# Cross-attention: high and low parts of q and k stacked on the contraction rows

**Trace summary.** The page is one execution under the profiler, slowest core; times in us unless marked ns, Lnnn a source line. Parts: engine busy times, 40 slices in busy tenths (PEclk is TensorE's granted clock), DMA queues, the critical chain, the costliest instruction groups (busy, mean ns, idle before and its releaser), DMA issues. The chain is left out here.

```text
span 1244.0 us, 20049 instructions
## 1 busy us (share of the span) xinstructions
PE 1063.2 (85%) x6787; PEld 630.9 (51%) x6802; DVE 819.2 (66%) x1768; ACT 675.2 (54%) x1375; POOL 360.3 (29%) x368
## 2 busy tenths in 40 slices
PE   7999999999979999999995788866888873299986
PEld 3564574564654444444442566642555552154464
DVE  3536526536426889998995677753777776999562
ACT  3433424425555888888884478762444434354332
POOL 2323413404310011000100566633455562212120
PEclk9999999999997999999997899986999995599999
DMA  9200000000001000000003100000000001000000
GB/s 359 112 1 0 0 0 0 0 0 1 1 26 52 2 2 1 2 2 2 2 2 107 39 1 2 1 1 1 2 1 2 1 1 34 15 3 26 26 17 17
DMA packets 8614, 26.77 MB, mean 22 GB/s; under 512 B 1488, under 2 KB 2768, under 8 KB 7888
## 3 DMA queue, kind: packets, MB, share of 16 engines
q1 hardware_dynamic: 8384, 25.38, 5.4%
q10 hardware_dynamic: 144, 0.26, 0.1%
HBM read 23.54 MB, written 2.10 MB: 21 GB/s over the span
## 5 line engine op out<-in xcount | busy, mean ns | idle before, releaser
L845 DVE TENSOR_REDUCE b_nmax<-b_sp 128x2 f32<-128x512 f32 x256 | 169.1, 682 | 25.5 <-PE b_sp L683 25.4
L780 ACT ACTIVATE b_pt<-b_tp 128x512 f32<-128x512 f32 x256 | 141.4, 603 | 8.7 <-PE b_tp L705 8.5
L418 ACT COPY a_rot<-a_proj 64x512 f32<-64x512 f32 x80 | 46.6, 582 | 151.1 <-PE a_proj L315 139.7
L509 DVE TENSOR_TENSOR a_t<-a_proj,a_cosT 128x512 f32<-128x512 f32 x80 | 55.0, 688 | 104.6 <-ACT a_rot L419 104.6
L315 PE MATMUL a_proj<-a_xT,a_wq 128*128 (+1 forms) x256 | 119.8, 606 | 3.1 <-DVE a_t L509 3.1
L357 PE MATMUL a_accp<-a_wo,a_og 128*128 128x256 f32 x512 | 116.5, 382 | 0.0
L480 POOL TENSOR_TENSOR a_qr<-a_t 128x512 f32<-128x512 f32 x64 | 81.2, 1268 | 105.2 <-DVE a_t L510 105.2
L357 PEld LDWEIGHTS a_accp<-a_wo,a_og 128*128 128x128 f32 x512 | 96.2, 190 | 23.6 <-issue 11.6
L1103 POOL TENSOR_TENSOR c_h<-c_h 128x512 f32<-128x512 f32 x64 | 79.7, 1266 | 44.6 <-DVE c_h L1103 43.4
L824 POOL TENSOR_TENSOR b_lo<-b_xf,b_hi 128x256 bf16<-128x256 f32 x32 | 21.5, 672 | 220.4 <-ACT b_xf L762 220.3
L683 PE MATMUL b_sp<-b_qks 32*128 32x256 bf16 x512 | 76.3, 275 | 3.7 <-ACT b_qks L771 0.8
(11 more groups left out here) (242 smaller groups left out, 2351.7 us busy)
## 6 DMA issues: line engine op xcount, KB each, us to landing
w_fw<-in_fw SPq DMA_DIRECT2D x1, 3072.0 KB, 18.7
a_wq<-in_wqT SPq DMA_DIRECT2D x4, 512.0 KB, 8.7
a_wo<-in_woT SPq DMA_DIRECT2D x1, 2048.0 KB, 13.6
X<-in_x SPq DMA_DIRECT2D x1, 2048.0 KB, 19.3
b_cs<-in_ctx SPq DMA_DIRECT2D x1, 1920.0 KB, 7.8
e_v<-in_ctxT SPq DMA_DIRECT2D x6, 256.0 KB, 2.7
out<-X SPq DMA_DIRECT2D x3, 512.0 KB, 3.2
f_zq_in<-in_zq_in SPq DMA_DIRECT2D x1, 1408.0 KB, 7.1
```

The lines of the kernel that those rows point to most:

```text
L509: nc.vector.tensor_tensor(t1[:, m % 2, :], proj[n % 3][:, :], cosT[:, :], ALU.mult).then_inc(rope_free, 1)
L780: nc.scalar.activation(pt[:, u % 2, hh, :, :].rearrange("p k n -> p (k n)"), tp[hh % 2][:, :], ACT.Exp, scale=float(DC) ** -0.5).then_inc( ...
L845: nc.vector.tensor_reduce(nmax[:, u % 2, n, :], sp_[n % 2][:, :].rearrange("p (q n) -> p q n", q=QT), AX.X, ALU.max, negate=True).then_inc ...
```

**Old kernel.**

| what | before |
|---|---|
| median time of 3 runs (lowest to highest), us | 1245.01 (1243.86 to 1246.22) |
| the profiled execution: its time / its span, us | 1245.87 / 1244.0 |
| busy in the span, us: TensorE, VectorE, ScalarE, GpSimd | 1063.2, 819.2, 675.2, 360.3 |
| score products of this stage (L683): first and last start, us | 378.0, 657.3 |
| busy from 520 to 590 us: TensorE, VectorE, ScalarE, GpSimd | 65.10, 63.63, 61.26, 7.01 |

**Task.**

```python
x = _layernorm(x + _L0_attn_ref(x, ...))
x = _layernorm(x + _L0_xattn_ref(x, ctx_2048, Wq, bq, Wk, bk, Wv, bv))   # here
x = _layernorm(x + _L0_ffn_ref(x, ...))
...
def _L0_xattn_ref(x1, x2, Wq, bq, Wk, bk, Wv, bv):
    H, D_MODEL, D_HEAD = 8, 64, 8
    ...
    q, k, v = proj(x1t, Wq, bq), proj(x2t, Wk, bk), proj(x2t, Wv, bv)
    scores = jnp.einsum('bhqd,bhkd->bhqk', q, k) / jnp.sqrt(D_HEAD)
    attn = jax.nn.softmax(scores, axis=-1)
    out = jnp.einsum('bhqk,bhkd->bhqd', attn, v)
    ...
```

**Modification.** The two bf16 parts of q and k come to lie in one tensor, 64 rows for the high part of a sequence and the other 64 for its low part. One spreading product over 128 rows then takes the place of two that accumulated. ScalarE casts the high part in two halves of 64 rows, each for its sequence, and GpSimd writes each low part onto the other 64 partitions. The table of the spreading matrices is half as large. The steps of ScalarE, VectorE and TensorE are listed in another order, with other lags for the norm's steps.

```diff
--- before.py
+++ after.py
@@ -566,6 +566,7 @@
 UNITS = 2 * 2 * TILES
 STRIP = P // HALF
 QT = D // P
+DQ = HALF * D // P
 ROW_M, ROW_1, ROW_2, ROW_3 = 0, 8, 16, 24
 
 
@@ -578,7 +579,7 @@
         ("xw_qk", [2, P], f32),
         ("xw_v", [P], f32),
         ("xbias_qk", [3], f32),
-        ("xscatter", [16 * P // 2], f32),
+        ("xscatter", [8 * P // 2], f32),
         ("xbias_v", [1], f32),
         ("xgather", [2, 2, P], f32)))
 
@@ -593,10 +594,10 @@
         sem = lambda n: ctx.enter_context(nc.semaphore("b_" + n))
 
         w_qk, w_v, bias_qk, scatter_w, bias_v, gather = cross.dst
-        scatter = scatter_w[:, :].bitcast(bf16).rearrange("p (k h j n) -> p k h j n", k=2, h=2, j=4)
+        scatter = scatter_w[:, :].bitcast(bf16).rearrange("p (k j n) -> p k j n", k=2, j=4)
         cs = sb("cs", [P, TILES, D])
         xf = sb("xf", [P, 2, 2, D])
-        hi, lo = sb("hi", [P, 2, 2, D], bf16), sb("lo", [P, 2, 2, D], bf16)
+        parts = sb("parts", [P, 2, 2, 2, D], bf16)
         qks = sb("qks", [P, KEPT, 2, D], bf16)
         qm = sb("qm", [P, 2, D], bf16)
         nmax = sb("nmax", [P, 2, HALF, QT])
@@ -623,7 +624,7 @@
         s = {n: sem(n) for n in names}
         block = ctx.enter_context(nc.Block())
         strip = lambda hh: slice(STRIP * hh, STRIP * (hh + 1))
-        LAST_LAG = 19
+        LAST_LAG = 17
         inside = lambda u: 0 <= u < UNITS
         ends = lambda u, period: inside(u) and u % period == period - 1
 
@@ -665,12 +666,11 @@
 
                 if inside(u):
                     t, j = u // 4, u % 4
-                    pe.wait_ge(s["lo_ready"], 2 * (t + 1))
+                    pe.wait_ge(s["lo_ready"], 4 * (t + 1))
                     wait_past(pe, s["qks_ready"], u)
                     for k in range(2):
-                        for h, part in enumerate((hi, lo)):
-                            ins = nc.tensor.matmul(projp[:, k * D:(k + 1) * D], scatter[:, k, h, j, :], part[:, t % 2, k, :],
-                                                   start=(h == 0), stop=(h == 1))
+                        ins = nc.tensor.matmul(projp[:, k * D:(k + 1) * D], scatter[:, k, j, :], parts[:, t % 2, j // 2, k, :],
+                                               start=True, stop=True)
                     ins.then_inc(s["sc_full"], 1)
 
             def scores(u, n):
@@ -737,8 +737,8 @@
                 scores_t(u - 6, 3)
                 spread(u - 3)
                 max_rows(u - 5)
+                scores(u - 4, 2)
                 sum_keys(u - 6)
-                scores(u - 4, 2)
                 scores_t(u - 5, 0)
                 scores_t(u - 5, 1)
                 scores(u - 4, 3)
@@ -758,7 +758,9 @@
                     act.wait_ge(s["px_full"], 2 * t + k + 1)
                     wait_past(act, s["sc_full"], 4 * (t - 1))
                     src = mp[:, D:2 * D]
-                    nc.scalar.activation(hi[:, t % 2, k, :], src, ACT.Identity, bias=bias_qk[:, k:k + 1], scale=1.0)
+                    for par in range(2):
+                        own = slice(S * par, S * (par + 1))
+                        nc.scalar.activation(parts[own, t % 2, par, k, :], src[own, :], ACT.Identity, bias=bias_qk[own, k:k + 1], scale=1.0)
                     nc.scalar.activation(xf[:, t % 2, k, :], src, ACT.Identity, bias=bias_qk[:, k:k + 1], scale=1.0)\
                         .then_inc(s["hi_ready"], 1)
 
@@ -800,14 +802,14 @@
                     ins.then_inc(s["out_read"], 1)
 
             for u in range(UNITS + LAST_LAG):
-                keep_x(u - 1)
                 exp_head(u - 6, 2)
                 exp_head(u - 6, 3)
+                keep_spread(u - 3)
                 keep_output(u - 7)
-                keep_spread(u - 3)
                 keep_sums(u - 6)
                 exp_head(u - 5, 0)
                 exp_head(u - 5, 1)
+                keep_x(u)
 
         @block.gpsimd
         def _(pool):
@@ -816,17 +818,29 @@
             pool.wait_ge(consts, 2)
             nc.gpsimd.memset(vs[:, :, :, :, DC:DC + 1], 1.0).then_inc(consts, 1)
 
+            scaled, lowered = [], []
+
             def low(n):
 
                 t, k = n // 4, n % 4
                 if inside(n) and k < 2:
                     pool.wait_ge(s["hi_ready"], 2 * t + k + 1)
-                    nc.gpsimd.tensor_tensor(lo[:, t % 2, k, :], xf[:, t % 2, k, :], hi[:, t % 2, k, :], ALU.subtract)\
-                        .then_inc(s["lo_ready"], 1)
+                    for par in range(2):
+                        own, other = slice(S * par, S * (par + 1)), slice(S * (1 - par), S * (2 - par))
+                        if n == 0 and par == 0:
+                            pool.wait_ge(consts, 3)
+                        if scaled:
+                            pool.wait_ge(s["rstd_ready"], len(scaled))
+                        wait_past(pool, s["lo_ready"], len(lowered))
+                        lowered.append(n)
+                        nc.gpsimd.tensor_tensor(parts[other, t % 2, par, k, :], xf[own, t % 2, k, :], parts[own, t % 2, par, k, :],
+                                                ALU.subtract).then_inc(s["lo_ready"], 1)
 
             def norm_scale(u):
 
                 if ends(u, 8):
+                    scaled.append(u)
+                    wait_past(pool, s["lo_ready"], len(lowered))
                     rstd_step(nc, pool, s["var_ready"], s["rstd_ready"], u // 8, mv[:, u // 8 % 2, :, :], 2, shared["neg_half"])
 
             for u in range(UNITS + LAST_LAG):
@@ -928,28 +942,28 @@
                     norm_apply(nc, dve, s["rstd_ready"], u // 8, X, u // 4 - 1, 2, pair(u)[0], pair(u)[2])
 
             for u in range(UNITS + LAST_LAG):
+                normalize(u - 12)
                 eps(u - 16)
-                normalize(u - 12)
+                keep_v(u - 1)
                 max_high(u - 5)
+                max_low(u - 5)
+                max_head(u - 4, 0)
+                count(u - 15)
+                apply(u - 16)
+                max_head(u - 4, 1)
+                add_max(u - 5)
+                max_head(u - 4, 2)
+                merge(u - 15)
                 invert(u - 11)
-                max_low(u - 5)
-                keep_v(u - 1)
-                max_head(u - 4, 0)
-                add_max(u - 5)
-                max_head(u - 4, 1)
-                count(u - 14)
+                max_head(u - 4, 3)
                 add_residual(u - 13)
-                merge(u - 14)
-                max_head(u - 4, 2)
-                max_head(u - 4, 3)
-                apply(u - 19)
 
 
 def _cross_layouts(a):
 
     w = np.zeros((P, 2, P), np.float32)
     bias = np.zeros((P, 3), np.float32)
-    spread = np.zeros((P, 2, 2, 4, P), np.uint16)
+    spread = np.zeros((P, 2, 4, P), np.uint16)
     gather = np.zeros((P, 2, 2, P), np.float32)
     one = np.float32(1.0).view(np.uint32) >> 16
     for k, (wn, bn) in enumerate((("L0_xattn_Wq", "L0_xattn_bq"), ("L0_xattn_Wk", "L0_xattn_bk"))):
@@ -963,7 +977,7 @@
                 for k, rows in enumerate((((ROW_1, ROW_2), (ROW_3,)), ((ROW_1, ROW_3), (ROW_2,)))):
                     for h in range(2):
                         for r0 in rows[h]:
-                            spread[S * par + c, k, h, 2 * par + half, r + r0 + np.arange(DC)] = one
+                            spread[(vals, dens)[h] + c, k, 2 * par + half, r + r0 + np.arange(DC)] = one
                 gather[r + np.arange(DC), par, half, vals + c] = 1.0
                 gather[r + DC, par, half, dens + c] = 1.0
     for hh in range(HALF):
```

**Effect.** Change in run time: +1.1%.

The kernel became slower: 1259.32 us (median of 4 runs, 1258.16 to 1259.74) against 1245.13 us (4 runs), a ratio of 1.0113 with a 95% interval of 1.0095 to 1.0130. The forecast was 1237 us, faster.

The account below looks back on a forecast made before the run. TensorE was taken as the fullest engine, giving back 14 us; with VectorE (3.98 us a unit) and ScalarE then the limits, only some 8 us was expected, a unit of about 4.25 us: 1237 us, range 1227 to 1247.

Parts of the forecast that it names:

- TensorE is the fullest engine and gives back 14 us (0.22 us for each of 64 units): Cross-attention stage: TensorE, fullest at 4.07 us a unit, loses two of four spreading matmuls and falls to 3.85, 14 us total.
- Two more casts a tile, 0.24 us a unit, set against ScalarE's free time: Two more half-height casts on ScalarE per tile, 477 ns each, lift ScalarE from 3.83 to at most 4.07 us a unit.
- GpSimd's four subtractions cost VectorE 2 us: GpSimd's four subtractions a tile for two slow VectorE's small subtraction running during one, 2 us over the stage, guessed.
- The new order helps: Third head's scores ahead of value sums and query casts ahead of output copies feed VectorE sooner; no size given.
- The other side: ScalarE, now fullest, delays exponentials and sums TensorE awaits, maximum rows added later: 4.45 us a unit, 1250 us; chance slower 0.16.

**Why the prediction was wrong.**

**The main cause.** Casting q and k in two halves of 64 rows put one more instruction into each of 32 places of ScalarE's sequence, and in the two of four units that hold a cast that sequence sets the pace: copy of the value sums, two exponentials, casts, two exponentials, value sums on TensorE, next copy. (Beside the cast of k it also holds four copies of the output, and there ScalarE has no free time at all.) With the half casts alone put into the kernel before, it took 1264.13 us against 1244.68 us, 19.5 us more, by itself more than the 14.2 us that the change lost. The steps with a cast (a step is the time from one copy of the value sums to the next; four make a tile) grew there from 4.31 and 5.30 to 4.90 and 5.90 us; those without stayed. With one wide cast in place of the two, in the changed kernel, most of the loss went: the four steps of a tile fell from 18.46 to 17.72 us, where they had been 17.52 before, and the ratio to the kernel before from 1.0113 to 1.0045.

**TensorE is the fullest engine and gives back 14 us (0.22 us for each of 64 units): wrong, the first step that failed.** The size was if anything too small, but the spreading products are not in the sequence that sets the pace. With the products of the low parts left out of the kernel before, TensorE was busy for 60.46 us in 70 instead of 65.10, 4.64 / 16 = 0.29 us less a unit, and the kernel took 1244.02 us, a ratio of 0.9998 (0.9989 to 1.0008). A share of 93% was read as a limit; those products were done while the sequence ran beside them.

**Two more casts a tile, 0.24 us a unit, set against ScalarE's free time: the second failed step, with the price of a cast nearly right.** That half the rows cost about the time of all was right: 466 ns against 477. Wrong was to spread it over four units and to set it against free time. In the step of the q cast ScalarE's free time lies behind the exponentials, where it waits for the value sums (0.55 us), and can't take up an instruction that stands ahead of them; in the step of the k cast it has none. So each cast step paid in full: 32 casts at the prediction's own 0.477 us would have been 15.3 us more. The term was also too small: from the first cast to the next exponential it took 1.32 us for 0.71, 0.61 us more, not 0.477.

**GpSimd's four subtractions cost VectorE 2 us: the number came by luck.** VectorE's small subtraction of the maxima went from 161 to 195 ns in the mean, 64 x 0.034 = 2.2 us of VectorE. But with the new order alone in the kernel before, GpSimd's subtractions unchanged, it took 194 ns, and in the changed kernel not one of the 64 ran during a subtraction of GpSimd. So the order of VectorE's steps did it, where this subtraction now stands right behind the cast that it needs. In the kernel before, 26 of the 64 ran during one of GpSimd's subtractions, and only 4 took over 300 ns, as the 0.53 us that the prediction went by. VectorE did not become the limit, either: after the change it was busy 62.65 us of 70.

**The new order helps: right in its sign.** Put into the kernel before alone, it gave a ratio of 0.9979 (0.9965 to 0.9992), 2.2 us.

**The other side** was named in the prediction (ScalarE holds up the exponentials and sums that TensorE waits for), but at 4.45 us a unit and as the rare case. It came at 18.46 / 4 = 4.62 us, and not by the later addition of the maxima: the new order alone made the kernel no slower (ratio 0.9979), and with the PSUM bank given back early, so that the maximum-row products no longer wait for it, the changed kernel took 1263.21 us. The trace of before held a sign of it: the copies of the value sums started 4.31 and 5.30 us apart in the two steps with a cast, and 3.86 and 4.05 in the others. TensorE makes its q and k projections in those steps as well, so that the sign alone would not have settled it; the runs did.

**The sum.** The four steps of a tile took 17.52 us before, 18.46 after and 18.71 with the half casts alone, and there are 16 tiles. Half casts alone cost 16 x (18.71 - 17.52) = 19.0 us in the steps. The rest of the change takes 16 x (18.71 - 18.46) = 4.0 us off again. Alone in the kernel before, the order gives 16 x 0.05 = 0.8 us in these steps, 0.04 in each step with a cast, and two spreading products less give none. The steps without a cast are 3.80 and 3.95 us in the changed kernel, with half casts or with one wide cast, and by neither of the two changes alone (3.92 and 4.01 with the order, 3.85 and 4.06 with fewer products); whether the two together bring that was not tried.

**What to carry to other kernels.**

When three engines are each 90% busy, the busy shares don't say which one sets the pace: take the start-to-start distance of one instruction that every step has, sort it by what the steps hold, and follow the loop of waits that closes it; an engine with free time in the mean can be full in one step of four. What was taken off an engine beside that loop returned nothing here (4.64 us of TensorE in 70, ratio 0.9998), and an instruction put into it was paid in full each time (19.5 us for 32 half casts), whatever free time its engine had elsewhere. An instruction on half the partitions cost as much as one on all (466 and 477 ns); one that wrote both halves, with the unwanted part overwritten later, was cheaper than two (0.93 us for 1.32 up to the next exponential).

**What the runs showed of the hardware.**

In the kernel before, full-height instructions of ScalarE (128 rows) started before the end of the one ahead: the fp32 copy 0.36 us after a bf16 cast of 0.48 us, the next exponential 0.35 us after the fp32 copy of 0.49 us. Behind a half cast (64 rows) of the changed kernel nothing did: two took 0.94 us, the second began with the end of the first, and the full-height copy behind them began 0.95 us after the first one's start (530.43, 531.38). The first half cast itself began 0.11 us before the end of the full-height exponential ahead of it. The output copies of 64 rows, 0.37 us each, were likewise 0.38 us apart. The Trainium skill, on the page "ScalarE: Activation LUTs", section "What ACT_TABLE_LOAD costs", says that back-to-back activations overlap by about 93 ns. For most full-height neighbours this case shows 0.10 to 0.16 us, for the exponential behind the copy of the value sums 0.04 to 0.08; behind a half cast it shows none. Why that is so, and whether the half height or the change of partitions does it, was not tried. By an estimate from these starts it makes 0.47 - 0.36 = 0.11 us at the end of each half cast, 0.22 of the 0.61 us more from the first cast to the next exponential.

The cast of 512 columns on all rows, in place of the two half casts, took 692 ns: its second 256 columns took 692 - 477 = 215 ns, less than half of a second instruction.
